# Second mixture's experts: one Gelu per group on ScalarE, and a VectorE copy into the rounded part

**Profiler page.** One profiled execution on the slowest core, in us unless ns is written; L12 is line 12 of the kernel. 1 busy time (PEld: TensorE's weight loads), 2 busy tenths in 40 slices (PEclk: granted clock), 3 DMA queues, 4 the chain that ended last, 5 costly groups with the idle time before them and its releaser, 6 DMA issues. The chain is left out here.

```text
span 4183.0 us, 87112 instructions
## 1 busy us (share of the span) xinstructions
PE 3065.5 (73%) x17107; PEld 2429.7 (58%) x17108; DVE 2511.5 (60%) x7218; ACT 1544.4 (37%) x3510; POOL 2411.3 (58%) x2405
## 2 busy tenths in 40 slices
PE   2677666677799975499647962999999999654882
PEld 1444434444577764399546851777777777553882
DVE  5333333333588887455476873666666666785555
ACT  1333333333455543366320001444444444321661
POOL 3777777777344545433205735777777777535441
PEclk6777777777899985699878985999999999855996
DMA  5333333333100003333335641333333333223446
GB/s 189 106 105 105 105 105 104 104 105 104 59 14 14 15 15 109 111 98 96 121 107 146 169 120 33 103 102 102 102 102 103 102 102 102 70 81 121 121 125 215
DMA packets 285538, 419.48 MB, mean 100 GB/s; under 512 B 99996, under 2 KB 200213, under 8 KB 285210
## 3 DMA queue, kind: packets, MB, share of 16 engines
q0 software_dynamic: 102240, 264.04, 22.1%
q1 hardware_dynamic: 161194, 114.53, 9.9%
q10 hardware_dynamic: 22032, 40.12, 3.0%
HBM read 336.67 MB, written 81.49 MB: 100 GB/s over the span
## 5 line engine op out<-in xcount | busy, mean ns | idle before, releaser
L464 POOL DMA_INDIRECT att_rows<-projected,att_picked x782 | 798.0, 1020 | 263.6 <-issue 194.7
L569 PE MATMUL agg_part<-agg_rows,agg_hot 128*128 x1760 | 691.2, 535 | 312.1 <-ACT agg_rows L519 139.1
L464 POOL DMA_INDIRECT agg_rows<-normed,agg_picked x782 | 745.5, 953 | 282.5 <-issue 217.5
L569 PEld LDWEIGHTS agg_part<-agg_rows,agg_hot 128*128 128x128 f32 x1760 | 406.7, 256 | 596.2 <-issue 542.9
L519 ACT ACTIVATE agg_rows<-agg_rows,agg_group_weight 128x256 f32<-128x256 f32 x782 | 354.9, 501 | 667.9 <-DMA agg_rows<-normed,agg_picked 667.9
L541 DVE TENSOR_TENSOR sums<-sums,agg_part 128x257 f32 x440 | 186.5, 424 | 631.2 <-PE agg_part L569 628.7
L2293 ACT ACTIVATE att_source<-att_rows 128x528 f32 x440 | 283.2, 644 | 572.2 <-SPq L2268 456.0
L2389 PE MATMUL att_part<-att_weighted,att_hot 128*128 128x260 f32 x1760 | 489.7, 401 | 1.4 <-DVE att_weighted L2333 1.4
L1502 POOL DMA_INDIRECT results<-mix_experts_result,mix_experts_result_id x220 | 213.3, 969 | 373.3 <-DVE mix_experts_result L1594 339.8
L2372 PEld LDWEIGHTS att_ps_logit<-att_table,att_hot_turned 128*128 128x128 f32 x1760 | 242.7, 190 | 227.8 <-issue 218.2
L2393 PE MATMUL att_ps_warm<-att_warm,att_ident 128*128 128x512 f32 x880 | 361.3, 491 | 0.0
(11 more groups left out here) (371 smaller groups left out, 6449.2 us busy)
## 6 DMA issues: line engine op xcount, KB each, us to landing
maxima_spread<-look ACTq DMA_DIRECT2D x153, 256.0 KB, 3.2
mix_experts_rows<-slots SPq DMA_DIRECT2D x110, 258.0 KB
mix_sum_got<-results SPq DMA_DIRECT2D x28, 896.0 KB
agg_rows<-normed,agg_picked POOLq DMA_INDIRECT x782
att_rows<-projected,att_picked POOLq DMA_INDIRECT x782
projected<-attention_sums SPq DMA_DIRECT2D x7, 910.0 KB
nodes<-x SPq DMA_DIRECT2D x7, 896.0 KB, 13.0
normed<-nodes SPq DMA_DIRECT2D x7, 896.0 KB, 5.6
```

The source lines that it names most:

```text
L464: pool.indirect_dma_start(rows[:, half * U + u, g, 0:width], None, source, bass.IndirectOffsetOnAxis(picks.picked[:, at, u * GE + g:u * GE ...
L569: last_mm = pe.matmul(part[u % 2][:, :], hot[:, u % HOT, g, :], rows[:, ds(place, 1), g, :].rearrange("p o d -> p (o d)"), start=(g == 0), ...
```

**Starting point.**

- time, median of 3 runs: 4187.16 us (4185.49 to 4188.89)
- profiled execution: 4184.77 us, span 4183.0 us
- busy over the span: PE 73%, PEld 58%, DVE 60%, ACT 37%, POOL 58%
- second mixture's experts, steady: about 3880 to 4100 us of the span, granted clock 1.00
- ACT, Gelu into `h_hi` (L1539) and into `full` (L1540): 598 and 594 ns, x56 each
- DVE, `h_lo` (L1584), `result` (L1594), `f_lo` (L1562): 693, 691 and 680 ns, x56 each
- DVE, `result_id` (L1573) and the three small ones before it: 161, 219, 160 and 161 ns, x56 each

**Task.**

```python
for e in range(8):
    h = jax.nn.gelu(tokens @ w1[e] + b1[e], approximate=False)
    y = h @ w2[e] + b2[e]
    out = out + combine[:, e:e + 1] * y      # two experts a token
```

**Change tried.** In the second mixture (`gated` is false) ScalarE takes the Gelu once, into `full`, and signals it on a new semaphore. VectorE waits for that, copies `full` into the rounded `h_hi`, and then forms `h_lo` as before. The first mixture is left as it was.

```diff
+        full_ready = st.sem("full_ready")
...
                         else:
                             after(act, h_ready[l], i - 1)
-                            act.activation(h_hi[l][:, u % 2, :, :], ps_h[l][u % 2][:, :, :], moe.func)
                             act.activation(full[:, u % 2, :, :], ps_h[l][u % 2][:, :, :], moe.func
-                                           ).then_inc(h_hi_ready[l], 1)
+                                           ).then_inc(full_ready, 1)
...
             def split_hidden(l, g, u):
                 par = u % 2
+                if not gated:
+                    dve.wait_ge(full_ready, g + 1)
+                    after(dve, out_ready, g - 1)
+                    dve.tensor_copy(h_hi[l][:, par, :, :], full[:, par, :, :]).then_inc(h_hi_ready[l], 1)
                 dve.wait_ge(h_hi_ready[l], g + 1)
```

**Outcome.** New time over old: 0.997, so close to no change.

The changed kernel takes 4174.76 us (median of 9 runs, 4169.29 to 4176.76) against 4185.49 us for the kernel before (9 runs, 4181.63 to 4188.89) on the same chip. The ratio is 0.997, 95% interval 0.9961 to 0.9979, so it is faster by 9 to 16 us, some 0.3%.

A forecast was written before the change was run, and what follows sets the result against it. The prediction took result, scatter, landing and row numbers to bound a group: 5.6 plus 2.45 us is 8.05 us for two steps, 4.03 a group. Saving 0.17 us in 52 groups, about 9 of 4187 us, gave 4178 us, range 4163 to 4190.

The forecast's parts named there:

- ScalarE's ring: Second mixture's experts: product, two Gelus 0.50 us apart, two weight copies, next product; said to cause TensorE's 0.55 us gap.
- the full 0.50 us between the two Gelus: Second mixture's experts: dropping the second Gelu was to take one step of 0.50 us out of the loop through ScalarE.
- TensorE's 3.75 us: Second mixture's experts: TensorE alone was to bound a group at about 3.75 us, giving 23 us over some 52 groups.
- the ring of result, scatter, landing and row numbers: Second mixture's experts: row numbers four groups on come two steps later, so 8.05 us per two steps, 4.03 a group.
- Its two terms: 5.6 us from a result's end to the row numbers, and VectorE's 2.45 us from those to the next result's end.
- a 0.40 us issue gap: On VectorE, between row numbers and the end of the next result: 0.40 us of issue, counted within about 2.45 us.
- 8.05 us: Time two steps must hold from one result's end to the next's: landing interval 5.6 us plus VectorE's 2.45 us.
- the copy, at about 0.42 us on VectorE: Priced by the nearest cast, 0.42 us; VectorE's 2.76 us of work with 0.40 issue grows to about 3.6, still fitting.
- The way to a slower result: Copy delays GpSimd's scatter issue by 0.42 us: 8.6 us for two steps, 4.3 a group, about 4192 us; chance 0.10.
- the longer landing: The 5.9 us interval read from a result's end at 3952.60 to row numbers at 3958.51; 5.6 us was taken instead.
- the scatter ring: Loop of result, scatter, landing and row numbers: was to hold a group at 4.03 us, leaving 0.17 us gain per group.
- The forecast of 9 us: Second mixture's experts: 0.17 us saved in each of 52 groups, about 9 us of 4187; chance of faster 0.46.

**Why the time came near the forecast, for another reason than the forecast gave.**

The main cause of the measured gain: in the second mixture's experts a ring of TensorE and ScalarE sets the time of a group (product, Gelu, two weight copies, next product), and the change makes it 0.25 us shorter, 4.21 to 3.96 us. Over 55 steps that is 14.5 us in the traces; the measured ratio of 0.997 (0.9961 to 0.9979) is 9 to 16 us. With the second Gelu left out and no copy added the step was 3.95 us, so the whole gain comes from the missing Gelu, and the copy costs nothing.

- **That ScalarE's ring bounds a group, and the second Gelu is a step of it**: right. Before and after, the product starts 0.10 to 0.28 us after the second weight copy ends, in every one of 47 groups, and the step followed the ring in the runs that changed it alone.
- **That the ring gives back the full 0.50 us between the two Gelus, so that only TensorE's 3.75 us would stand behind it**: wrong, and this is the step of the prediction that failed first. The ring gave 0.25 us. Between the Gelu and the weight copies ScalarE loads the number of the next group's expert into a register, and the copies' addresses need it. The kernel before covered the load with its two Gelus: moving the load ahead of the wait for the product left its step at 4.21 us. The changed kernel has only one Gelu to cover it, and the first weight copy starts 0.72 us after that Gelu. With the load moved ahead in the changed kernel it started 0.50 us after, and the step was 3.75 us, the very bound predicted for TensorE alone. The trace of before could not show this as idle time: ScalarE was busy while the load ran. It does record the load, 0.28 us at 3953.9 us, 0.1 us after the start of a first Gelu, which the prediction did not take into account. The rule that fits is in the Trainium skill, Perfetto Trace Analysis, section Sequencer Loop: engine instructions are pushed into a queue, and control instructions are run by the sequencer itself; the trace agrees, as in the changed kernel the load began at 3954.6 us beside the Gelu of 3954.55 us, and its cost vanished when it was placed ahead of the wait. The Trainium skill, DMA: Bandwidth & Descriptors, section Latency and other measured facts, gives a `tensor_load` a floor of about 600 ns; the trace does not agree, as this load took 274 to 288 ns on ScalarE in the steady groups of the changed kernel.
- **That the gain would be stopped by the ring of result, scatter, landing and row numbers, at 4.03 us a group**: wrong. With the row numbers moved so that the waits for landings fell from 22.2 us to 0.9 us, the step stayed at 3.97 us. And with the load moved instead, the order of the row numbers as in the change, the step fell to 3.75 us, below the 4.03 us that this ring was said to enforce. Its two terms were too large. The mean from the end of a result to the row numbers was 5.4 us in that run, 5.6 having been assumed. From row numbers to the end of the next result VectorE took 2.16 us, 2.45 having been assumed from the sum of single durations and a 0.40 us issue gap: VectorE's instructions start up to 0.1 us before the one ahead ends, and of the 0.40 us of issue only 0.20 us was left. The two intervals follow each other and so fill two steps in any trace (8.42 us before the change); as measured lengths they are no bound, and the run that closed them in 7.5 us shows that 8.05 us was not needed.
- **That the copy, at about 0.42 us on VectorE, fits and delays nothing**: right. It took 0.45 us, ended in time for the rest to be ready at least 1.9 us before TensorE multiplied by it, and leaving it out did not move the step. The Trainium skill, VectorE: DVE Perf Modes, section The perf-mode tier table, has float32 copies within SBUF at twice the rate and `tensor_tensor` not; the trace agrees in the direction, with 451 ns for the cast and 714 ns for the subtraction of the same shape, a factor of 1.6.
- **The way to a slower result, the copy delaying the scatters by its own 0.42 us**: it did not happen. (Its sum was off too: with the longer landing, 5.9 + 0.42 + 2.45 makes 8.77 us for two steps, not 8.6.) The mean issue of a scatter went from 970 to 1000 ns, and the end of a result to the start of its scatter stayed at 0.79 us.

So two wrong terms met: the ring with ScalarE gave half of what was counted, and the scatter ring, which was to take more than half away, took nothing. The forecast of 9 us and the measured 9 to 16 us agree by that luck, and not by the mechanism that was argued.

**What to carry to other kernels.**

When an instruction is taken out of a ring, look in the code for what its engine did behind it: register loads and address arithmetic that are not counted as busy may have been running in its shadow, and they take part of the gain. They do stand in the trace, as the sequencer's rows in the source view of their line. Where such a load does not depend on the wait, place it ahead of the wait; here that was worth another 0.20 us of 3.96 us a group. A wait that appears in most groups of a trace is not yet the limit: take its cause away, and see whether the step moves.

**What the hardware showed that was not expected.**

On VectorE too a register load shows as the time that other work leaves bare. There the load ahead of `result` begins with the later of two things: the start of the instruction in front, and the end of the product that `result` reads. From that to the start of `result` it was 0.88 us in the mean in the kernel before, where the product came last, and 0.90 us with ScalarE's load moved, where the instruction in front did. So the idle time depends on both: 0.20 us behind a 0.69 us instruction with the product long done, 0.79 us behind one of the same length with the copy left out, where the product ended 0.60 us after that one had begun, and 0.83 us behind one of 0.16 us with the row numbers moved. Over 56 groups the idle time before `result` put down to issue went from 17.2 to 44.9 us when the row numbers were moved in between. These are the groups by shape of the kernel after and of the run with the row numbers moved:

```profile
L1598 DVE TENSOR_TENSOR mix_experts_result<-mix_experts_ps_out,mix_out_bias 128x512 f32<-128x512 f32 x56 | 38.7, 692 | 19.6 <-issue 17.2 <-DMA results<-mix_experts_result,mix_experts_result_id 2.1
```

```profile
L1603 DVE TENSOR_TENSOR mix_experts_result<-mix_experts_ps_out,mix_out_bias 128x512 f32<-128x512 f32 x56 | 38.7, 692 | 47.6 <-issue 44.9 <-DMA results<-mix_experts_result,mix_experts_result_id 2.7
```

The issue of a scatter on GpSimd took 970 ns in the kernel before and 972 ns with the copy left out, but 1000 ns in the kernel after and 1031 ns with ScalarE's load moved. With the row numbers moved it took 981 ns, and with both moved 979 ns, though the copy was there. In the kernel after one took 1.22 us beside a cast that ran at the same time; but with ScalarE's load moved, 27 of the 32 issues over 1.02 us ran beside no cast. So the cause stays open, and it did not reach the step.
